# Conv over routed 8x8 patches: three taps of lots 0 and 1 read straight from DRAM in every group

**Trace summary.** The page is one execution under the profiler, slowest core; times in us unless marked ns, Lnnn a source line. Parts: engine busy times, 40 slices in busy tenths (PEclk is TensorE's granted clock), DMA queues, the critical chain, the costliest instruction groups (busy, mean ns, idle before and its releaser), DMA issues.

```text
span 198.0 us, 11469 instructions
## 1 busy us (share of the span) xinstructions
PE 107.0 (54%) x4894; PEld 102.4 (52%) x4894; DVE 118.9 (60%) x270; ACT 91.9 (46%) x253; POOL 76.0 (38%) x236
## 2 busy tenths in 40 slices
PE   0004106865742937886733973771919863981940
PEld 0003106855642926885733963771919753980940
DVE  3796921661598366756793559937791492294164
ACT  2687345847552675245922465268434604430000
POOL 0850367355303670248034440356136605571000
PEclk9999999797996695569696799697696998899695
DMA  5984998293889678995899697977996879598402
GB/s 206 460 355 138 324 256 277 80 323 103 253 283 327 210 281 245 393 311 218 232 360 347 193 297 256 351 232 297 270 387 175 316 184 329 199 264 285 166 0 106
DMA packets 41553, 50.93 MB, mean 257 GB/s; under 512 B 31136, under 2 KB 33312, under 8 KB 40480
## 3 DMA queue, kind: packets, MB, share of 16 engines
q1 hardware_dynamic: 38560, 37.93, 60.9%
q10 hardware_dynamic: 2976, 12.82, 16.8%
HBM read 17.32 MB, written 14.43 MB: 160 GB/s over the span
## 4 chain that ended last, share of the span: by engine, by line
SPq 40%; DMA 29%; PE 9%; DVE 8%; issue 5%; ACTq 4%; ACT 4%; DVEq 0%
SPq L168 24%; DMA XG<-windows 23%; SPq L142 9%; PE conv_bank L513 8%; SPq L173 5%; DMA XG<-XG 4%; ACTq L121 2%; DMA XT<-x 2%; SPq L158 2%; ACT WS L431 2%; DVE STATS L255 1%; ACTq L132 1%; ACT WIND L420 1%; DVE BLK L327 1%; DVE WP L350 1%
## 5 line engine op out<-in xcount | busy, mean ns | idle before, releaser
L513 PE MATMUL conv_bank<-XG,WS 128*32 128x64 f32 x4800 | 95.7, 254 | 59.7 <-DMA XG<-XG 49.4
L513 PEld LDWEIGHTS conv_bank<-XG,WS 128*32 128x32 f32 x4800 | 91.4, 133 | 62.0 <-DMA XG<-XG 51.2
L212 POOL COPY WS<-WP 128x192 f32 x200 | 62.4, 358 | 96.8 <-issue 60.3
L431 ACT COPY WS<-WP 128x192 f32 x200 | 54.7, 348 | 75.2 <-issue 39.6
L320 DVE STREAM_TRANSPOSE YT<-conv_bank 128x320 f32<-128x320 f32 x40 | 19.8, 503 | 27.5 <-PE conv_bank L513 27.5
L255 DVE BATCH_NORM_STATS2 STATS<-XT 128x6 f32<-128x512 f32 x16 | 10.2, 680 | 15.7 <-DMA XT<-x 15.7
L420 ACT COPY WIND<-XN 128x2500 f32<-128x2500 f32 x8 | 19.0, 2375 | 0.2
L327 DVE STREAM_TRANSPOSE BLK<-YT 128x1024 f32<-128x1024 f32 x8 | 18.2, 2276 | 1.1
L495 PE MATMUL logit_bank<-GATE,CONST 128*100 128x8 f32 x40 | 5.8, 253 | 19.3 <-DVE GATE L285 19.3
L495 PEld LDWEIGHTS logit_bank<-GATE,CONST 128*100 128x100 f32 x40 | 4.9, 188 | 20.2 <-issue 15.4
L271 DVE TENSOR_REDUCE ROWSUM<-XN 128x136 f32<-128x1360 f32 x8 | 12.2, 1527 | 0.0
(11 more groups left out here) (36 smaller groups left out, 49.4 us busy)
## 6 DMA issues: line engine op xcount, KB each, us to landing
XG<-XG SPq DMA_DIRECT2D x30, 490.0 KB, 3.7
windows<-WIND ACTq DMA_DIRECT2D x8, 1250.0 KB, 5.4
XG<-windows SPq DMA_DIRECT2D x60, 125.0 KB, 3.9
XT<-x SPq DMA_DIRECT2D x8, 512.0 KB, 6.7
out<-XT SPq DMA_DIRECT2D x16, 256.0 KB
XG<-XG SPq DMA_DIRECT2D x16, 240.0 KB, 3.8
XG<-windows SPq DMA_DIRECT2D x32, 62.5 KB
XG<-ones ACTq DMA_DIRECT2D x1, 1250.0 KB, 10.9
```

The costliest lines, as they stand in the source:

```text
L212: last = nc.gpsimd.tensor_copy(WS[:, at % RING, ACT_PAIRS + i, :], WP[:, bass.ds(index[i], PAIR)])
L431: last = nc.scalar.copy(WS[:, at % RING, i, :], WP[:, bass.ds(index[i], PAIR)])
L513: last = nc.tensor.matmul(o, WS[:, lot, n % LOT * 2 + b // 2, column:column + C], taps, start=kx == 0, stop=kx == TAPS - 1)
```

**Starting point.**

| | us |
|---|---|
| median of 3 runs | 199.62 |
| lowest, highest | 199.05, 201.73 |
| the profiled execution | 199.84 |
| its span in the trace | 198.0 |
| mean granted clock of TensorE | 0.843 of full speed |

**Computes.**

```python
xn      = group_norm(x, groups=32)                    # per image and channel
patched = patchify(pad(xn), 8)                        # (32*25, 32, 10, 10)
logits  = patched.mean((2, 3)) @ Wg + bg              # 8 experts
probs   = softmax(logits)
routing = one_hot(argmax(logits)) * probs
outs    = [relu(conv3x3(patched, Wexp[e]) + bexp[e]) for e in range(8)]
out     = x + unpatchify(sum_e routing[:, e] * outs[e])
```

**Modification.** All of group 0's treatment of lots 0 and 1 becomes that of every group. `read_direct` replaces `read_first`, `read_upper(g, 0)` and `shift(g, 0)`: three tap rows by four images, twelve DMAs of 100 KB in runs of 320 B. SP issues the eight of ky = 0 and 1 first thing in its turn, ACT the four of ky = 2 after its copies of lot 1. In group 0 they are shared six and six. The image load and the store, which is now one DMA of 512 KB instead of two halves (only the last group keeps halves), come between the direct reads and the reads of parts 1 and 2. At the start, the windows of group 1 are copied by DVE (ahead of `selection(0)`) and no longer by ACT, and ACT's `write_windows(1)` goes behind its copies of lot 0. TensorE waits ahead of lot 0 for `first_loaded` and `third_loaded` of the group.

```diff
+FIRSTS = 16 * (TAPS - 1) * GI
+DIRECTS = 16 * GI
+FIRST_SP = [(0, b) for b in range(GI)] + [(1, 0), (1, 1)]
+FIRST_ACT = [(1, 2), (1, 3)] + [(2, b) for b in range(GI)]
+STEADY_SP = [(ky, b) for ky in range(TAPS - 1) for b in range(GI)]
+STEADY_ACT = [(TAPS - 1, b) for b in range(GI)]
...
+        def read_direct(engine, g, pieces):
+            engine.wait_ge(windows_written, 16 * (g + 1))
+            if g > 0:
+                engine.wait_ge(conv_done, LOTS * (g - 1) + PART[1])
+            for ky, b in pieces:
+                rows = bass.AP(XG, ky * KEPT + b * NP * PATCH, [[ROWS * KEPT, C], [PATCH, PART[1] * LOT], [1, TAP]])
+                source = windows_dram[g % WB].rearrange("(b n j) w -> b j n w", b=GI, j=C)[b]
+                engine.dma_start(rows, source[:, 0:PART[1] * LOT, ky * WIN:ky * WIN + TAP]
+                                 ).then_inc(third_loaded if ky == TAPS - 1 else first_loaded, 16)
...
-            read_first(sp, range(TAPS - 1))
+            read_direct(sp, 0, FIRST_SP)
             read_upper(0, 1)
             read_upper(0, 2)
             shift(sp, 0, 1)
             shift(sp, 0, 2)
             for g in range(GROUPS):
+                if g + 1 < GROUPS:
+                    read_direct(sp, g + 1, STEADY_SP)
                 if g > 0 and g + 3 < GROUPS:
                     if g + 3 >= XB:
-                        sp.wait_ge(out_stored, 32 * (g + 3 - XB + 1))
+                        sp.wait_ge(out_stored, 16 * (g + 3 - XB + 1))
                     load_x(g + 3)
-                if g + 1 < GROUPS:
-                    read_upper(g + 1, 0)
-                    shift(sp, g + 1, 0)
-                if g > 0:
-                    stores(g - 1)
+                if g > 0:
+                    store(g - 1)
                 if g + 1 < GROUPS:
                     read_upper(g + 1, 1)
                     read_upper(g + 1, 2)
                     shift(sp, g + 1, 1)
                     shift(sp, g + 1, 2)
...
             routing(0)
             probability(0)
+            dve.wait_ge(normalised, 2)
+            dve.wait_ge(windows_written, 16)
+            nc.vector.tensor_copy(*patches_of_image()).then_inc(windows_ready, 1)
             selection(0)
...
                 if g >= WB:
                     for part in range(1, SPLITS):
                         act.wait_ge(upper_loaded[part], UPPERS * (g - WB + 1))
-                    if g > WB:
-                        act.wait_ge(upper_loaded[0], UPPERS * (g - WB))
-                    else:
-                        act.wait_ge(first_loaded, FIRSTS)
-                        act.wait_ge(lower_loaded[0], LOWERS)
+                    act.wait_ge(first_loaded, FIRSTS * (g - WB + 1))
+                    act.wait_ge(third_loaded, DIRECTS * (g - WB + 1))
...
             exponent(0)
-            windows(1)
-            write_windows(1)
+            read_direct(act, 0, FIRST_ACT)
             act.wait_ge(pairs_laid, 3)
             act.wait_ge(index_ready, 1)
             copies(0, 0)
-            read_first(act, [TAPS - 1])
+            write_windows(1)
             for lot in range(1, LOTS - 1):
                 copies(0, lot)
...
                     for lot in range(LOTS - 1):
                         copies(g + 1, lot)
+                        if lot == 1:
+                            read_direct(act, g + 1, STEADY_ACT)
...
-            pe.wait_ge(first_loaded, FIRSTS)
             with nc.tensor.Fori(1, GROUPS + 1) as turn:
                 for lot in range(LOTS):
-                    if lot in PART:
+                    if lot == 0:
+                        pe.wait_ge(first_loaded, turn * FIRSTS)
+                        pe.wait_ge(third_loaded, turn * DIRECTS)
+                    elif lot in PART:
                         pe.wait_ge(lower_loaded[PART.index(lot)], turn * LOWERS)
```

More of the change, by code:

```diff
@@ L42 @@
 LOWERS = 16 * (TAPS - 1)
-FIRSTS = 16 * TAPS * GI - LOWERS
+FIRSTS = 16 * (TAPS - 1) * GI
+DIRECTS = 16 * GI
 SPREAD = KEEP * KEEP
+FIRST_SP = [(0, b) for b in range(GI)] + [(1, 0), (1, 1)]
+FIRST_ACT = [(1, 2), (1, 3)] + [(2, b) for b in range(GI)]
 C_OWN, C_CODE, C_SPAN, C_HOME, C_PAIR, C_BIAS, C_END = 0, 256, 264, 296, 496, 556, 564
+STEADY_SP = [(ky, b) for ky in range(TAPS - 1) for b in range(GI)]
+STEADY_ACT = [(TAPS - 1, b) for b in range(GI)]
 def build(nc, x, wgs, wtab, ones, consts, out):
@@ L108, in build @@
         pool_copied = [sem(f"pool_copied{lot}") for lot in range(LOTS)]
-        first_loaded = sem("first_loaded")
+        first_loaded, third_loaded = sem("first_loaded"), sem("third_loaded")
         upper_loaded = [sem(f"upper_loaded{part}") for part in range(SPLITS)]
@@ L137, in shift @@
             size = (last - first) * PATCH - (TAPS - 1) * WIN
-            engine.wait_ge(upper_loaded[part], UPPERS * (g if part == 0 else g + 1))
+            engine.wait_ge(upper_loaded[part], UPPERS * (g + 1))
             for ky in range(1, TAPS):
@@ L142, in shift, with patches_of_image @@
                 engine.dma_start(rows, source).then_inc(lower_loaded[part], 16)
+        def patches_of_image():
+            return (WIND[:].rearrange("p (v h r s) -> p v h r s", v=NB, h=NB, r=WIN),
+                    bass.AP(XN, 0, [[PITCH * PITCH, 128], [PS * PITCH, NB], [PS, NB], [PITCH, WIN], [1, WIN]]))
         def lay_even(e):
@@ L168, in read_upper, with store, store_half @@
                     sp.dma_start(rows, source[:, first:last]).then_inc(upper_loaded[part], 16)
[L170 to L174, removed]
+            def store(g):
+                sp.wait_ge(out_ready, 2 * (g + 1))
+                sp.dma_start(out_rows[g], XT[g % XB][:]).then_inc(out_stored, 16)
+            def store_half(g, q):
+                sp.wait_ge(out_ready, 2 * g + q + 1)
+                sp.dma_start(out_rows[g][:, q * HALF:(q + 1) * HALF],
+                             XT[g % XB][:, q * HALF:(q + 1) * HALF]).then_inc(out_stored, 16)
             load_x(0)
@@ L199, in _ @@
                     shift(sp, g + 1, 2)
-            stores(GROUPS - 1)
-            sp.wait_ge(out_stored, 32 * GROUPS)
+            for q in range(2):
+                store_half(GROUPS - 1, q)
+            sp.wait_ge(out_stored, 16 * (GROUPS + 1))
         @block.gpsimd
@@ L419, in windows @@
                     act.wait_ge(windows_written, 16 * g)
[L420 to L423, removed]
+                nc.scalar.copy(*patches_of_image()).then_inc(windows_ready, 1)
             def copies(g, lot):
```

**Forecast.** DMA was taken as the bound behind SP's queue of reads, landings and shifts. Six turns -5.2 and the start -2.0 made -7.2: span 190.8, time 192.6, median 192.4 us, 3.6% faster; range 188.0 to 200.0.

**Outcome.** Change in run time: -1.3%.

The changed kernel takes 199.98 us (median of 20 runs, 196.3 to 202.3) against 200.91 for the kernel before in the same session: a ratio of 0.987, 95% interval 0.982 to 0.992. Ratios are taken over undisturbed executions alone, six of these twenty, so they are not the quotients of the medians. By the ratio the change is 1.3% faster, by the medians 0.5%; both are under the 2% that a comparison here tells apart, and both are short of the 3.6% forecast. The 192.4 us were not reached. The profiled execution took 199.03 us, with a span of 197.1.

The account below looks back on a forecast made before the run.

Parts of the forecast that it names:

- image and store: SP's turn: image load issued 5.2 us later, its loop just under a turn; later store costs nothing; nothing taken.
- The circle: Loop from SP's direct reads over image, statistics, root, picks and lot 1 back: least 17.8 us, long 27.3, middle 20.5.
- B: SP's turns 1 to 4: image loop sets the turn, slower, decides from about 24 us; 209 at 26; chance 0.14.
- A: DMA engines: the transfers fill the hole and more, so no change, 198.0 us; chance 0.22.
- Part 0 on SP and on DMA: Each turn: SP alone would gain 2.3 us, not taken; DMA work grows 0.4 to 1.3, taken as 1.0.
- -5.2 us: Six turns between shifts of groups 1 and 7: six holes of 11.2 us gone, 116.6 against 121.8 us.
- the signs named: Profile: no landing before part 0's shift, SP's 15 read waits become 9 or so, DMA share 0.93 or above.
- a flat price for every run under 512 B: Direct reads on DMA: 320 B costs what 400 B does, 1.7 us more a turn; six turns end at -1.0.
- Third tap on ACT: ACT's four DMAs after copies of lot 1: 2.6 us a turn at most, mostly hidden; nothing taken.
- The start: Group 0: TensorE begins at 26 to 27.5 us instead of 30.25, part 1 reads earlier; -2.0 us, ends 0 and -4.
- The end: From 178.91 us on: nothing changes but one store, three lots take 6.94 us; 0.
- Rival C: SP's and ACT's queues: direct reads overlap, DMA follows SP, 2.3 us a turn; some -11, 188.6 us; chance 0.17.

Follow-up runs that it names:

- Image halfway: Changed kernel with the image load between SP's first four and last four direct reads: 190.42 us, ratio 0.948 to the kernel before.
- the image first: Changed kernel with the image load ahead of SP's direct reads and their wait for lot 1: 191.39 us, ratio 0.953 to the kernel before.
- e6_again: Same kernel as e6_third_early, run again on a different chip: 187.02 us, ratio 0.929 to the kernel before.
- e12_image_in_hole: Kernel of e6_again with the image load one step further ahead, between the previous turn's last reads and shifts: 186.96 us, ratio 0.921 to the kernel before.
- e6_third_early: Changed kernel with image load before SP's direct reads and ACT's four before its copies of lots 0 and 1: 188.66 us, ratio 0.936 to before.

**Why the prediction was wrong.**

**The step that failed** is the one on image and store: "its middle is just under the length of a turn, and I take nothing". The circle was found and its stations were right, but its length was taken too short. What the turns at 105.13 and 126.47 showed: the eight direct reads 6.2 and 7.4 us (5.2 in the prediction; a single issue took up to 1.49), the image from issue to statistics 6.0 and 6.1 (4.5 and 9.1 stood as bounds), statistics to root 1.8 (1.7), root to the end of lot 1 7.3 (6.4; lot 1 ran at a granted clock of 0.50, behind a wait of 3.16 us for the probability, and took 3.3 us instead of 1.84). That is 21.3 and 22.6, where 20.5 was taken. The 20.5 has no sum behind it: the middle of the prediction's own 17.8 and 27.3 is 22.6, and its terms with the median landing of 6.7 us make 20.0. Against a turn of 22.0 before, nothing is left of the gain.

**The comparison was wrong too.** B was to decide "from about 24", since I held its length against the turn of the kernel before. The right measure is the turn that the change would otherwise reach, about 20 us: from there on, each microsecond of the circle takes a microsecond of the gain. So B was not a case for a slower kernel only; between 20 and 22 it eats the gain and leaves "no change", and for that I had only A, another mechanism. "Image halfway" shows this edge: some 2.4 us off the circle give back all.

**Part 0 on SP and on DMA.** The waits ahead of part 0's shift went as forecast (30.5 to 9.7 us), and the added transfers cost 0.4 us a group, the lower end of 0.4 to 1.3; I had taken 1.0. "-5.2 us" for six turns became +0.3, where the prediction's own 121.8 us is 1.8 short, since it begins at the shift of part 2. With the image first the six turns, 54.21 to 171.62 us, take 117.4 us, so -6.2: this part was right in its mechanism, and a little more than forecast, once nothing longer stood over it. Of the signs named, the waits ahead of a shift went from 15 to 9, but the DMA share stayed at 0.87 instead of 0.93; it is 0.93 with the image first. The prediction had weighed a flat price for every run under 512 B at 1.7 us a turn; the queues show 0.4. It had put this beside the rule of the Trainium skill's "DMA: Bandwidth & Descriptors", section Specifications, which asks for at least 512 B in a transfer for the line rate. At what size a step would lie was not tried here.

**Third tap on ACT**, "I take nothing for the wait": this step failed too. It costs some 3 us once the image is out of the way (`e6_again` at 0.929 against "image halfway" at 0.948, on the same chip). In the change it is not hidden either: its landing stands in the chain twice, and without it the ratio is 0.952 instead of 0.987. How the loss divides between the image and the third tap stays open, since taking out either gives back nearly all.

**The start**: TensorE began at 25.45 us (26 to 27.5 forecast), and its lot 1 hung on ACT's exponent at 35.68, as said. The reads of parts 1 and 2 went out at 47.99 instead of 49.79 us, but their eight issues took 7.64 us instead of 5.46:

```profile
47.99 7.64 SPq L179 DMA_DIRECT2D XG<-windows  x8
```

So the shift came 0.4 us later, where -2.0 were forecast; alone the start is worth nothing. **The end**: 0 forecast, -1.6, by the clock.

**Two readings that don't come out.** Rival C adds 13.8 us and 2 to 3 from the start, but ends at -11; a loss of some 5 us to the image is in it and not priced. And the 3.33 us lot of the earlier trace rows was read as one at half clock, but the trace has a granted clock of 1.00 for it. The price itself is right: lot 1 took 3.26 us for 115 matmuls at 0.50 in the change.

**What to carry to other kernels.**

When a queue's order is changed, follow every transfer that now stands later through the in-order programs behind it until it comes back to the queue, and hold the length of that circle against the turn that the change is to reach, not the one that it leaves. Circles don't add, the longest counts, so a late transfer can cost the whole gain or nothing. Put loads with slack first where their consumer stands in an engine's order ahead of work on the critical path; it costs 0.6 us of issue.

**What the runs showed of the hardware.**

Register loads of table indices (TENSOR_LOAD) took 0.54 to 3.1 us in the changed kernel and 0.55 to 4.6 before, with the same code; the long ones stand beside transfers of windows and shifts. Whether these cause it was not tried. SP's issues of the same direct read took 0.58 to 1.49 us in the changed kernel. The last three lots took 6.94 us at a granted clock of 0.75 after a pause of TensorE of 4.43 us, and 5.25 to 5.28 at 1.00 after pauses of 0.41, 3.12 and 3.53 us (the change, `e6_again`, `e12_image_in_hole`). But in `e6_third_early`, the same kernel as `e6_again`, they took 6.88 us at 0.75 after a pause of 3.45, so the length of the pause doesn't decide it. An end that looks untouched by an edit can move by 1.7 us.
